# Splitting the score and projection matmuls of a first attention into four column tiles of 32

## The chip, the cores and the metric

One Trainium2 chip, of which the program uses one core. The metric is the device time of one launch in microseconds (us); the time before is the median of three runs. A group of four engines does the work: TensorE (PE, with its weight loads shown apart as PEld), VectorE (DVE), ScalarE (ACT) and GpSimd (POOL); SyncE (SP) issues transfers.

## The reference

A small language-model tower over 16 sequences of 1,024 tokens with 64 channels: a convolution over embeddings, a first attention, a mixture of experts, a second attention without softmax, and a second mixture of experts. The change touches the first attention alone:

```
q, k, v = split(layernorm(x) @ W_qkv.T)            # 8 heads of 32
gate    = sigmoid(x @ W_gate.T + b_gate)
scores  = q k^T / sqrt(32)                          # 1024 x 1024 per head
attn    = softmax(scores, axis=-1)
out     = (attn^T v) * gate
h       = x + out @ W_final.T + b_final
```

Each sequence and head has 1,024 query rows, so there are 16 x 8 x 8 blocks of 128 queries by 1,024 keys: 1,024 score units.

## The kernel before

Five engines run programs of their own and meet at semaphores. The first attention (`emit_attention0`) does one sequence (a batch) after the other. `attention_schedule()` writes one list of events per batch by hand, and each engine walks the same list and does its part. A batch has 64 units u = 0 to 63 (two groups of four heads, eight query tiles). Around unit u stand:

- **score** (L676): PE computes a 128 x 1024 block of scores into one of three PSUM slots (`ring`), as two matmuls of 96 x 128 weights by a 96 x 512 moving tile. The 96 rows are three stacked 32-row pieces (high and low halves of q and k in fp16).
- DVE takes the negative row maximum (`nmax`, L750); ACT takes exp of the slot with the sum beside it (`exps`, L798), which frees the slot. A score three ring items later waits for that slot.
- **av** (L690): ten units later PE multiplies the exps by the scaled values. Each call writes 32 PSUM partitions, so four calls (one head each) make four column tiles of 32. The operands are fp32, and the profile shows each call as two MATMUL instructions, so that the four calls of a unit read "x8". At u = 12 and 13 (and 44, 45) two quarters fall together: "x16".
- DVE also does the reciprocals (`rz`, L757), the gating (`gated`, L762), the copy of a transposed batch (`xT`, L768) and the residual addition (`h`, L776).

The tables OWN, PREV and NEXT put further items between the units: q and k at u = 10, 13 and 42, 45, the gate at 28 and 57 (all three on L706: four matmuls of 128 x 128 weights by 128 x 512), v at 24 and 52 (L713), the transposes xT at 33 (L698), the final projection `proj` at 16 and 37 (L720). Each of them takes a ring slot. q, k, v and gate are read by ACT (L807, L811, L814), xT and proj by DVE.

The first batch and the last are written out; the 14 batches between are one hardware loop, `with eng.Fori(1, NB - 1)` (L625). It makes 13 jumps back to its start. All PE semaphores are settled at the end of the body.

Of the kernel before, what the change touches and what calls it, by code (L numbers as in the profile page):

```python
# [29 lines left out]
P = 128  # L30
# [5 lines left out]
HEADS, DH = 8, 32  # L36
GROUPS, HG = 2, 4
SCALE0 = DH ** -0.5
EPS = 1e-5
HALF = 512  # L40
# [525 lines left out]
def emit_attention0(nc, h_sb, stats, ident, w):  # L566
    mean, r1, r2 = stats[:, 0, :], stats[:, 2, :], stats[:, 3, :]
    schedule = attention_schedule()
    with ExitStack() as ctx:
# [11 lines left out]
        q_st = [sb(f"q_stack{g}", [3 * DH, HG, T], F16) for g in range(GROUPS)]  # L581
        k_st = [sb(f"k_stack{g}", [3 * DH, HG, T], F16) for g in range(GROUPS)]
# [38 lines left out]
        def turns(eng, body):  # L621

            body(None, 0, schedule[0])
            body(0, 1, schedule[1])
            with eng.Fori(1, NB - 1) as b:  # L625
                body(b, b + 1, schedule[2])
            body(NB - 1, None, schedule[3])

        @block.sync
        def _(sp):  # L630
            def body(b, b_next, events):
                for e in events:
                    if e.kind[:4] not in ("high", "low_"):
                        continue
                    sp.wait_ge(split_done.sem, split_done.take())
                    if e.kind in ("high_x", "low_x"):
                        part, halves = (hi[0], (LOWER, UPPER)) if e.kind == "high_x" else (lo[0], (UPPER, LOWER))
                        sp.dma_start(n_st[halves[0], :], part[LOWER, :]).then_inc(x_stacked.sem, 16)
                        sp.dma_start(y_st[halves[1], :], part[UPPER, :]).then_inc(x_stacked.sem, 16)
                        continue  # L640
                    i = 0 if e.kind[-1] == "q" else 1
                    stack = (q_st, k_st)[i][e.n]
                    part = (hi if e.kind[:4] == "high" else lo)[i]
                    for n in {"high_q": (0, 2), "low_q": (1,), "high_k": (0, 1), "low_k": (2,)}[e.kind]:
                        for h in range(HG):
                            sp.dma_start(stack[n * DH:(n + 1) * DH, h, :],
                                         part[h * DH:(h + 1) * DH, :]).then_inc(stacked[e.n].sem, 16)
                for q in (split_done,):
                    q.settle(sp)
            turns(sp, body)  # L650

        @block.tensor
        def _(pe):
            slot_free["act"].open(pe)
            out_free.open(pe)
            w.wait(pe)
            pe.wait_ge(w_scaled.sem, w_scaled.take(2))

            def body(b, b_next, events):
                for e in events:  # L660
                    if e.kind in READER:
                        tile = ring[e.slot]
                        if e.kind == "score" and e.n % (TILES * HG) == 0:
                            stack = stacked[e.group]
                            pe.wait_ge(stack.sem, stack.take(STACK_DMAS * 16))
                        if e.kind == "xT":
                            pe.wait_ge(staged.sem, staged.take())
                        if e.kind == "proj" and e.final:
                            pe.wait_ge(out_free.sem, out_free.take())
                        if e.kind == "q" and e.n == 0:  # L670
                            pe.wait_ge(x_stacked.sem, x_stacked.take(4 * 16))
                        free = slot_free[e.slot_reader]
                        pe.wait_ge(free.sem, free.take())
                    if e.kind == "score":
                        for j in range(2):
                            last = nc.tensor.matmul(tile[:, j * HALF:(j + 1) * HALF],  # L676
                                                    q_st[e.group][:, e.head, e.tile * P:(e.tile + 1) * P],
                                                    k_st[e.group][:, e.head, j * HALF:(j + 1) * HALF],
                                                    start=True, stop=True)
                        last.then_inc(score_done.sem, 1)  # L680
                    elif e.kind == "av":
                        c, first = e.quarter, e.n % TILES == 0
                        if c == 0:
                            pe.wait_ge(vz_done.sem, vz_done.take())
                        if c == 0 and first:
                            pe.wait_ge(out_free.sem, out_free.take())
                        quarter = slice(c * T // 4, (c + 1) * T // 4)
                        for h in range(HG):

                            last = nc.tensor.matmul(outT[h * DH:(h + 1) * DH, quarter],  # L690
                                                    vz[:, e.n % EG, h * DH:(h + 1) * DH],
                                                    e_sb[:, e.n % EG, h, quarter], start=first and c % 2 == 0,
                                                    stop=e.n % TILES == TILES - 1, skip_group_check=True)
                        if c == 3:
                            last.then_inc(e_free.sem, 1)
                    elif e.kind == "xT":
                        for t in range(TILES):
                            last = nc.tensor.transpose(tile[:, t * P:(t + 1) * P], yn[:, t, :], ident[:, :])  # L698
                        last.then_inc(item_done["dve"].sem, 1)
                    elif e.kind in ("q", "k", "gate"):  # L700
                        col = e.n * P + (HEADS * DH if e.kind == "k" else 0)
                        weight, stack = (wy_hl, y_st) if e.kind == "gate" else (wn_hl, n_st)
                        for j in range(2):
                            cols = slice(j * HALF, (j + 1) * HALF)
                            for n in range(2):
                                last = nc.tensor.matmul(tile[:, cols], weight[n][:, col:col + P], stack[:, cols],  # L706
                                                        start=(n == 0), stop=(n == 1))
                        last.then_inc(item_done["act"].sem, 1)
                    elif e.kind == "v":
                        col = 2 * HEADS * DH + e.n * P  # L710
                        for t in range(TILES):
                            for n in range(2):
                                last = nc.tensor.matmul(tile[:, t * P:(t + 1) * P], n_st[:, t * P:(t + 1) * P],  # L713
                                                        wn_hl[n][:, col:col + P], start=(n == 0), stop=(n == 1))
                        last.then_inc(item_done["act"].sem, 1)
                    elif e.kind == "proj":
                        for i in range(TILES // 2):
                            t = e.n * TILES // 2 + i
                            for g in range(GROUPS):
                                last = nc.tensor.matmul(tile[:, i * D:(i + 1) * D], gated[g][:, t * P:(t + 1) * P],  # L720
                                                        w_f[:, g, :], start=(g == 0), stop=(g == 1))
                        last.then_inc(item_done["dve"].sem, 1)
                    elif e.kind == "out" and e.final:
                        pe.drain().then_inc(sums_ended.sem, 1)
                for q in (w_scaled, *slot_free.values(), out_free, vz_done, staged, x_stacked, *stacked):
                    q.settle(pe)
            turns(pe, body)

        @block.vector
# [1258 lines left out]
```

## Time and profile before

| | |
|---|---|
| median of 3 runs | 3011.26 us (3010.32 to 3012.48) |
| profiled execution | 3009.74 us, span 3007.9 us |
| PE busy | 2669.9 us (89%) |
| DVE busy | 2121.7 us (71%) |
| ACT busy | 1962.6 us (65%) |
| POOL busy | 1165.0 us (39%) |
| first attention, scores from first to last | 283.7 to 1676.2 us |

The span lies 1.84 us under the profiled execution's own time, and that lies 1.52 us under the median. Busy is the share in which an engine has an instruction running; a matmul's end is modelled, and PE's figure counts overlapping matmuls once. In the timeline rows below the columns are start (us), length (us), engine, line, operation, output and inputs, shapes and count; a bracket holds the idle time before and what ended it. A matmul's shape reads weight rows * weight columns, then the moving tile.

### The profile page before, as it was taken

The numbers are of one execution on the slowest core, as the hardware profiler recorded it, in microseconds if no ns is written. First come the engines' busy times: TensorE is split into PE (matmuls) and PEld (weight loads), VectorE is DVE, ScalarE is ACT, GpSimd is POOL, SyncE is SP. The second block draws the span as 40 slices with busy tenths as digits, with TensorE's granted clock in tenths as the row PEclk, the third lists the DMA queues.
The fourth block names the chain that finished last, engine by engine and source line by source line (L and its number), as shares of the span: only waits on it lengthen the run. The fifth ranks groups of instructions, "written<-read, shape, count | busy, mean of one in ns | idle before, by whom it ended". The sixth has DMA issues, their size and how long they took to land. (4 is left out here: it accounts for less than half of the span.)

```text
span 3007.9 us, 49452 instructions
## 1 busy us (share of the span) xinstructions
PE 2669.9 (89%) x18838; PEld 1056.3 (35%) x18838; DVE 2121.7 (71%) x2984; ACT 1962.6 (65%) x2875; POOL 1165.0 (39%) x1062
## 2 busy tenths in 40 slices
PE   6883999999999999999999589999979999999375
PEld 4441232322233232223332234444434445544221
DVE  3444989999998999899899755555544555555577
ACT  2233999999999999999999445655553344333253
POOL 5552443333244333323432244544532222221366
PEclk9995999999999999999999789999998999999697
DMA  7651211111111111111111022121210000000011
GB/s 200 176 162 29 50 44 34 49 42 40 37 49 46 32 47 42 42 34 49 49 32 40 1 65 78 57 85 57 71 43 1 0 0 0 0 0 0 11 53 49
DMA packets 87005, 142.49 MB, mean 47 GB/s; under 512 B 28257, under 2 KB 30498, under 8 KB 86946
## 3 DMA queue, kind: packets, MB, share of 16 engines
q1 hardware_dynamic: 75170, 99.74, 12.4%
q0 software_dynamic: 11776, 41.97, 4.8%
q8 instruction: 36, 0.59, 0.1%
q14 instruction: 23, 0.19, 0.0%
HBM read 78.19 MB, written 4.72 MB: 28 GB/s over the span
## 5 line engine op out<-in xcount | busy, mean ns | idle before, releaser
L750 DVE TENSOR_REDUCE nmax<-ring 128x1 f32<-128x1024 f32 x1024 | 1191.3, 1210 | 125.4 <-PE ring L676 122.5
L798 ACT ACTIVATE exps<-ring,nmax 128x1024 f32<-128x1024 f32 x1024 | 1141.0, 1115 | 112.1 <-DVE nmax L750 110.6
L676 PE MATMUL ring<-k_stack,q_stack 96*128 96x512 f16 x2048 | 624.5, 387 | 57.5 <-ACT exps L798 28.1
L690 PE MATMUL outT<-exps,vz 128*32 128x256 f32 x8192 | 640.7, 391 | 0.9 <-DVE gated L762 0.5
L832 POOL TENSOR_TENSOR vz<-v,rz 128x128 f32<-128x128 f32 x257 | 102.8, 400 | 893.3 <-DVE rz L757 829.8
L1087 ACT ACTIVATE hid<-hps,b 128x1024 f32<-128x1024 f32 x256 | 285.1, 1114 | 199.1 <-PE hps L1028 197.8
L690 PEld LDWEIGHTS outT<-exps,vz 128*32 128x32 f32 x8192 | 169.1, 108 | 418.5 <-issue 392.7
L1483 DVE TENSOR_SCALAR a<-sps 128x1024 f32<-128x1024 f32 x128 | 156.2, 1220 | 212.7 <-PE sps L1384 210.4
L1517 ACT ACTIVATE a<-a 128x1024 f32<-128x1024 f32 x128 | 135.3, 1057 | 254.8 <-DVE a L1483 254.8
L676 PEld LDWEIGHTS ring<-k_stack,q_stack 96*128 96x128 f16 x2048 | 122.7, 98 | 469.6 <-ACT exps L798 329.7
L1038 PE MATMUL yps<-hid,w 128*64 128x512 f32 x1024 | 267.0, 600 | 1.2 <-ACT hid L1087 1.2
L1395 PE MATMUL ops<-a,v 128*128 128x512 f32 x512 | 243.5, 598 | 10.4 <-ACT a L1517 9.8
L1144 POOL TENSOR_TENSOR acc<-acc,term 128x512 f32<-128x512 f32 x112 | 142.5, 1272 | 242.5 <-DVE term L1271 241.4
L1028 PE MATMUL hps<-xs,w1h 128*64 128x512 f16 x1024 | 198.3, 381 | 1.0 <-issue 0.9
L798 ACT ACTIVATION_READ_ACCUMULATOR exps<-ring,nmax 128x1 f32 x1024 | 198.2, 194 | 0.0
L1028 PE MATMUL hps<-xs,w1l 128*64 128x512 f16 x1024 | 198.1, 380 | 0.0
L1271 DVE SCALAR_TENSOR_TENSOR term<-yps,b,wb 128x512 f32<-128x512 f32 x112 | 84.0, 750 | 131.0 <-PE yps L1038 113.5
L247 POOL DMA_INDIRECT win<-in_table,idx x128 | 121.7, 951 | 85.9 <-PE psT L265 60.0
L1360 POOL TENSOR_TENSOR a_ql<-a_q,a_qh 128x1024 f16<-128x1024 f32 x16 | 42.1, 2630 | 282.8 <-DVE a_qh L1492 282.8
L265 PE MATMUL psT<-ident,win 128*128 128x128 f32 x640 | 95.0, 291 | 52.3 <-DVE winT L372 26.8
L844 POOL TENSOR_TENSOR split_lo<-split_in,split_hi 128x1024 f16<-128x1024 f32 x64 | 136.6, 2134 | 11.4 <-POOL split_hi L838 11.4
L372 DVE COPY winT<-psT 128x640 f32<-128x640 f32 x64 | 52.7, 823 | 124.1 <-PE psT L265 123.9
(247 smaller groups left out, 3539.5 us busy)
## 6 DMA issues: line engine op xcount, KB each, us to landing
wb<-m_spread SPq DMA_DIRECT2D x256, 128.0 KB, 3.0
q_stack<-split_hi SPq DMA_DIRECT2D x256, 64.0 KB, 2.0
k_stack<-split_hi SPq DMA_DIRECT2D x256, 64.0 KB, 2.0
q_stack<-split_lo SPq DMA_DIRECT2D x128, 64.0 KB, 2.0
k_stack<-split_lo SPq DMA_DIRECT2D x128, 64.0 KB, 2.0
out_h<-h SPq DMA_DIRECT2D x16, 256.0 KB
win<-in_table,idx POOLq DMA_INDIRECT x128, 3.9
n_stack<-split_hi SPq DMA_DIRECT2D x16, 128.0 KB, 2.2
```

The source lines that it names most:

```text
L676: last = nc.tensor.matmul(tile[:, j * HALF:(j + 1) * HALF], q_st[e.group][:, e.head, e.tile * P:(e.tile + 1) * P], k_st[e.group][:, e.head ...
L690: last = nc.tensor.matmul(outT[h * DH:(h + 1) * DH, quarter], vz[:, e.n % EG, h * DH:(h + 1) * DH], e_sb[:, e.n % EG, h, quarter], start=f ...
L750: nc.vector.tensor_reduce(nmax[:, e.head:e.head + 1], ring[e.slot][:, :], axis=AX.X, op=ALU.max, negate=True).then_inc(max_done.sem, 1)
L798: nc.scalar.activation(e_sb[:, k, e.head, :], tile[:, :], ACT.Exp, bias=nmax[:, e.head:e.head + 1], scale=1.0, accum_out=zsum[:, k, e.head ...
L844: nc.gpsimd.tensor_tensor(lo[i][:, :], split_in[i][:, :], hi[i][:, :], ALU.subtract).then_inc(split_done.sem, 1)
L1028: last = nc.tensor.matmul(hps[ht % 2][half, cols], w1[:, ht, half], xs[par][:, cols], start=(n == 0), stop=(n == 1), skip_group_check=True)
L1038: last = nc.tensor.matmul(yps[expert % 2][half * D:(half + 1) * D, :], w2_sb[:, ht, :], hid[ht % 2][:, half * HALF:(half + 1) * HALF], sta ...
L1087: nc.scalar.activation(hid[ht % 2][:, :], hps[ht % 2][:, :], ACT.Gelu, bias=b1_sb[:, ht:ht + 1], scale=1.0 / WS).then_inc(gelu_done.sem, 1)
L1144: step(nc.gpsimd.tensor_tensor(acc[:, :], acc[:, :], term[e % 2][:, :], ALU.add))
L1395: last = nc.tensor.matmul(ops_[:, cols], v_sb[par][:, m * P:(m + 1) * P], a_sb[m % 2][:, cols], start=(m == 0), stop=(m == TILES - 1), ski ...
L1483: nc.vector.tensor_scalar(a_sb[m % 2][:, :], sps[m % 2][:, :], 0.0, S1 ** -0.5, ALU.max, ALU.mult).then_inc(relu_done.sem, 1)
L1517: nc.scalar.activation(a_sb[m % 2][:, :], a_sb[m % 2][:, :], ACT.Square).then_inc(a_ready.sem, 1)
```

## The change

Every score matmul and every matmul of q, k and gate is cut into four, each with 32 weight columns and 32 PSUM partitions of output, and the same moving tile of 512 columns. Nothing is computed differently, and no event moves in any list.

```diff
                     if e.kind == "score":
                         for j in range(2):
-                            last = nc.tensor.matmul(tile[:, j * HALF:(j + 1) * HALF],
-                                                    q_st[e.group][:, e.head, e.tile * P:(e.tile + 1) * P],
-                                                    k_st[e.group][:, e.head, j * HALF:(j + 1) * HALF],
-                                                    start=True, stop=True)
+                            for c in range(HG):
+                                rows = slice(c * DH, (c + 1) * DH)
+                                last = nc.tensor.matmul(tile[rows, j * HALF:(j + 1) * HALF],
+                                                        q_st[e.group][:, e.head, e.tile * P + c * DH:
+                                                                      e.tile * P + (c + 1) * DH],
+                                                        k_st[e.group][:, e.head, j * HALF:(j + 1) * HALF],
+                                                        start=True, stop=True)
                         last.then_inc(score_done.sem, 1)
...
                             for n in range(2):
-                                last = nc.tensor.matmul(tile[:, cols], weight[n][:, col:col + P], stack[:, cols],
-                                                        start=(n == 0), stop=(n == 1))
+                                for c in range(HG):
+                                    rows = slice(c * DH, (c + 1) * DH)
+                                    last = nc.tensor.matmul(tile[rows, cols],
+                                                            weight[n][:, col + c * DH:col + (c + 1) * DH],
+                                                            stack[:, cols], start=(n == 0), stop=(n == 1),
+                                                            skip_group_check=True)
```

What this does to PE's program can be seen at two places. A row is a line, an operation, output and inputs, and the output's shape; "x" is a count. The first place is PE between two units with a k projection, u = 12 to 14 in the loop, before:

```order
L676 MATMUL ring<-k_stack,q_stack 128x512 x4
L690 MATMUL outT<-exps,vz 32x256 x8
L676 MATMUL ring<-k_stack,q_stack 128x512 x2
L690 MATMUL outT<-exps,vz 32x256 x8
L706 MATMUL ring<-n_stack,wn_hi 128x512
L706 MATMUL ring<-n_stack,wn_lo 128x512
L706 MATMUL ring<-n_stack,wn_hi 128x512
L706 MATMUL ring<-n_stack,wn_lo 128x512
```

and with the change:

```order
L678 MATMUL ring<-k_stack,q_stack 32x512 x16
L693 MATMUL outT<-exps,vz 32x256 x8
L678 MATMUL ring<-k_stack,q_stack 32x512 x8
L693 MATMUL outT<-exps,vz 32x256 x8
L711 MATMUL ring<-n_stack,wn_hi 32x512 x4
L711 MATMUL ring<-n_stack,wn_lo 32x512 x4
L711 MATMUL ring<-n_stack,wn_hi 32x512 x4
L711 MATMUL ring<-n_stack,wn_lo 32x512 x4
```

The order is the same; the wide matmuls have become fours, and all of this stretch now has the 32-column shape that av had alone. The second place is PE at the start of the loop body, behind the jump target, with numbered buffers, before:

```order
L690 MATMUL outT<-exps,vz 32x256 x4
L625 UNCONDITIONAL_BRANCH
L676 MATMUL ring0<-k_stack0,q_stack0 128x512 x2
L690 MATMUL outT<-exps,vz 32x256 x4
L676 MATMUL ring1<-k_stack0,q_stack0 128x512 x2
```

and with the change:

```order
L693 MATMUL outT<-exps,vz 32x256 x4
L625 UNCONDITIONAL_BRANCH
L678 MATMUL ring0<-k_stack0,q_stack0 32x512 x8
L693 MATMUL outT<-exps,vz 32x256 x4
L678 MATMUL ring1<-k_stack0,q_stack0 32x512 x8
```

A unit's two score matmuls, with a weight load each, have become eight. The items xT, v and proj keep 128 weight columns, so they now stand alone between 32-column neighbours.

## Rows read from the trace of the kernel before

**Rows 1.** Windows: the first of the 14 loop iterations; instruction counts in brackets.
```profile
core 0: us, PE busy (x) PEld busy (x) DVE busy (x) ACT busy (x) POOL busy (x), PEclk, DMA share, GB/s
369.00:456.50 87.50, 83.88 (x740) 26.08 (x736) 79.01 (x86) 81.53 (x137) 32.18 (x32) 1.00 0.18 43
```

**Rows 2.** Waits in the 13 later iterations: total us, times, longest.
```profile
ACT exps L798 <- DVE nmax L750: 79.5, 104, 1.7
DVE nmax L750 <- PE ring L676: 75.2, 91, 1.2
```

**Rows 3.** Timeline, plain units and the k item at u = 13.
```profile
733.89 0.60 PE L676 MATMUL ring<-k_stack,q_stack 96*128 96x512 f16 x2 [0.53 <-ACT exps L798]
...
734.84 2.46 DVE L750 TENSOR_REDUCE nmax<-ring 128x1 f32<-128x1024 f32 x2
735.42 0.61 PE L676 MATMUL ring<-k_stack,q_stack 96*128 96x512 f16 x2
735.96 1.07 PE L690 MATMUL outT<-exps,vz 128*32 128x256 f32 x16
736.08 1.11 ACT L798 ACTIVATE exps<-ring,nmax 128x1024 f32<-128x1024 f32 x1
736.96 0.39 PE L706 MATMUL ring<-n_stack,wn_hi 128*128 128x512 f16 x1
...
737.33 1.11 ACT L798 ACTIVATE exps<-ring,nmax 128x1024 f32<-128x1024 f32 x1
737.84 0.60 PE L676 MATMUL ring<-k_stack,q_stack 96*128 96x512 f16 x2
738.43 1.01 ACT L807 ACTIVATE split_in<-ring 128x1024 f32<-128x1024 f32 x1
738.47 1.22 DVE L750 TENSOR_REDUCE nmax<-ring 128x1 f32<-128x1024 f32 x1 [1.18 <-PE ring L676]
739.73 1.12 ACT L798 ACTIVATE exps<-ring,nmax 128x1024 f32<-128x1024 f32 x1 [0.29 <-DVE nmax L750]
```

**Rows 4.** Timeline, PE in the mixture of experts: column tiles of 64, fp32 then fp16.
```profile
1901.56 1.08 PE L1038 MATMUL yps<-hid,w 128*64 128x512 f32 x4
1902.47 0.39 PE L1028 MATMUL hps<-xs,w1h 128*64 128x512 f16 x2
1902.69 0.39 PE L1028 MATMUL hps<-xs,w1l 128*64 128x512 f16 x2
```

**Rows 5.** Timeline, behind a v item.
```profile
704.18 1.12 ACT L798 ACTIVATE exps<-ring,nmax 128x1024 f32<-128x1024 f32 x1
705.44 0.60 PE L676 MATMUL ring<-k_stack,q_stack 96*128 96x512 f16 x2
706.09 2.36 DVE L750 TENSOR_REDUCE nmax<-ring 128x1 f32<-128x1024 f32 x2 [0.81 <-PE ring L676]
706.42 1.01 ACT L811 ACTIVATE v<-ring 128x1024 f32<-128x1024 f32 x1
707.34 1.11 ACT L798 ACTIVATE exps<-ring,nmax 128x1024 f32<-128x1024 f32 x1
```

**Rows 6.** Timeline, PE's weight loads over the jump back of the loop.
```profile
718.15 0.16 PEld L690 LDWEIGHTS outT<-exps,vz 128*32 128x32 f32 x8 [0.42 <-issue]
719.27 0.13 PEld L676 LDWEIGHTS ring<-k_stack,q_stack 96*128 96x128 f16 x2 [0.96 <-PEq L66]
719.93 1.23 DVE L750 TENSOR_REDUCE nmax<-ring 128x1 f32<-128x1024 f32 x1 [0.22 <-PE ring L676]
```

**Rows 7.** DMA queues in the first loop iteration, 369 to 456.5 us: packets, MB, share.
```profile
q8 instruction: 6, 0.10, 0.5%
```

**Rows 8.** DMA queues in the 13 later iterations, 456.5 to 1593.5 us.
```profile
q1 hardware_dynamic: 34112, 47.75, 16.9%
```

**Rows 9.** The page's DMA issues: KB each, us from issue to landing.
```profile
q_stack<-split_hi SPq DMA_DIRECT2D x256, 64.0 KB, 2.0
...
win<-in_table,idx POOLq DMA_INDIRECT x128, 3.9
```

## The prediction

> **What bounds the kernel now.** I read the windows of the attention first, then the waits, then the timeline of one batch. In one loop iteration of 87.5 us PE is busy 83.88 us, ACT 81.53 and DVE 79.01 [rows 1]: three engines near full, so busy time alone does not name the bound. The waits do. In the 13 later iterations (1137 us) ACT waits 79.5 us for row maxima, and DVE waits 75.2 us for scores [rows 2]. ACT's waits are what the batch loses; DVE's count only where they reach ACT. So the question is which of DVE's waits are PE's fault.
>
> Two kinds of them exist. Behind a v item DVE waits 0.81 us, but the score it waits for started at 705.44, right behind the exp that ended at 705.30 and freed its slot, and ACT meanwhile has the v copy to do and runs on: copy at 706.42, next exp at 707.34 [rows 5]. A faster PE shortens nothing there. The same holds behind gate. Behind a k item it is different. At u = 12 to 14 PE goes without a break: scores at 733.89 and 735.42, sixteen av from 735.96, the k projection from 736.96, the next score at 737.84. DVE stands 1.18 us until 738.47, and ACT 0.29 us until 739.73 [rows 3]. There PE is late, and ACT pays.
>
> **What the cut does to PE.** Within one shape PE wastes nothing: four k matmuls take 736.96 to 737.84, 0.22 each. A score pair is two such streams, 0.44, yet av starts 0.54 behind it (735.42 to 735.96): 0.10 for the change of shape from 128 to 32 columns. Sixteen av are four groups of four; at 0.215 a group they stream 0.86 and took 1.00, so the change back costs 0.14 [rows 3]. That it is the shape and not the data type shows in the mixture of experts: four fp32 matmuls and fp16 ones behind them, both of 64 columns, follow at 0.91, which is two fp32 pairs of 0.43 and 0.05 besides, and an fp16 pair takes 0.22 for both its tiles [rows 4]. With the change score, av, q, k and gate all have 32 columns. I charge four fp16 tiles together 0.22, as four av tiles and as two fp16 tiles of 64 do. A unit of PE then costs 0.24 less, and a batch of 64 some 15 us less: 83.88 falls to about 68.5 of 87.5.
>
> **What of that reaches the end.** Term 1, the k items. The slot of the score at 737.84 was free when the exp of 736.08 ended, 737.19, and 0.15 for the signal (between the exp that ends at 704.18 + 1.12 = 705.30 and the score at 705.44 stand 0.14 [rows 5]): 737.34. PE with the change: score 733.89, av 0.43 later, 0.86 for the sixteen, score at 735.18 instead of 735.42, av, k at 736.48, next score at 737.34, just as its slot comes free [rows 3]. DVE starts at 737.97 instead of 738.47. ACT gains 0.12 ahead of it, because the second of the two maxima from 734.84 no longer waits (2.46 for two where 2.36 is usual [rows 3, 5]), and then takes k's copy 1.10 behind the exp and the next exp 0.92 behind the copy [rows 5], at 739.23 instead of 739.73. So 0.50 us per k item; there are two per batch but one in the last, 31: -15.5 us. Behind a q item ACT waits as well, but there gating comes between and DVE has no pause; it keeps its length.
>
> Term 2, the border items. xT and proj (three per batch) start up to 0.24 earlier, but now end with a change of shape of 0.10 that was not there. The bounds are -0.24 and +0.10 each, over 47 items -11 and +5 us; the two cancel nearly where DVE waits for the score behind the item, so I take 0. For v the added 0.10 lies in PE's wait for that exp's end [rows 5]; without this cover it would cost 0.1 x 31 = 3 us.
>
> Term 3, the score's own length. Eight av end 0.64 behind their start, two scores 0.60 [rows 3]: a score in eight pieces is done 0.00 to 0.04 later. At v and gate the chain exp end, score, maximum, exp is as long as ACT's copy (706.09 + 1.2 gives 707.3, the exp starts at 707.34 [rows 5]), so it counts: 62 items by 0.02, +1.3 us.
>
> Everything else is covered: of the saved 15 us per batch the rest falls into PE's waits for slots, since DVE's pace (1.22 and 1.23 a maximum) and ACT's (1.11 an exp) set the units [rows 3, 6]. POOL and SP do what they did; no transfer moves.
>
> Term 4, code loading, is what can turn the sign. The first loop iteration runs 740 matmuls and 736 weight loads, some 1,490 instructions with waits and register work [rows 1], and in it six packets of 0.10 MB in all came over the instruction queue [rows 7]: 16 KB, or about 250 instructions, a packet. In the 13 later iterations that queue has no row at all [rows 8]: the body of six packets stayed in PE's store. The change gives each of 64 scores six more matmuls and each of six projections twelve: 456 matmuls and as many loads, 912 more, a body of about 2,400 or 9 to 10 packets. Nothing in the trace shows a loop of that size. If the store no longer holds it, PE must fetch the loop's beginning anew at each of 13 jumps back. A packet itself takes 0.5% of 16 engines' 87.5 us over six, 1.2 us [rows 7]; a 64 KB transfer takes 2.0 us from issue to landing, the slowest kind 3.9 [rows 9]. A fetch asked for ahead of the jump could cost 0. I take 2.0, the nearest row for one small request with its landing. None of it is hidden: today the first weights behind the jump come at 719.27, and DVE already waits 0.22 for that score [rows 6]. 13 x 2.0 = +26 us, between 0 and 51.
>
> The Trainium skill, "Runtime: NRT & Kernel Launch", section Instruction fetch mechanics, gives PE a store of 2,048 instructions; by it 1,490 stay and 2,400 do not, which is the case I forecast. It also says there that only two pages are held and a jump outside them fetches; the trace disagrees, with 13 jumps over six packets and no packet.
>
> The other rule against this change is in "TensorE: Matmul & The Clock Gate", section Measured speedup vs span model: three column tiles gain 2.38, not 3. The av rows do not show such a loss, four tiles in 0.215. An estimate by the page: a group takes 1.26 times as long, a score 0.54 and k 1.08; the score at 737.34 moves to 737.8, term 1 shrinks to about 0.1 per item, and the sum would be some 12 us higher.
>
> **The sum.** -15.5 + 0 + 1.3 + 26 = +11.8 us on the profiled execution's 3009.74: 3021.5. The median lies 1.5 above that execution, so 3023.0 us.
>
> **The rivals.** *Kept code.* PE's store holds ten packets, and the jump costs what it does today. For it speaks that six stay without a single fetch, against it only the size, 1.6 times the largest body seen. Then terms 1 to 3 stand alone, -14.2 us, 2997.1, faster. The point that decides is the cost of a jump: above 14.2 / 13 = 1.1 us the gain is gone.
>
> *Hidden fetch.* The code is fetched anew, but asked for early or landed in about 1.2 us: 13 x 1.2 - 14.2 = +1.4 us, 3012.7, no change. For it speaks that the sequencer is ahead of the engine at the body's end; against it, that the next weights come 1.12 behind the last av already now, with nothing to fetch [rows 6].
>
> *Tiles not abreast.* If only two fp16 tiles of 32 stream at once, a score takes 0.86 and a projection 1.7: 68.5 + 64 x 0.43 + 6 x 0.86 = 101 us of PE per batch against 87.5, +216 us, 3227. The av rows and the 64-column rows speak against it; untested is only the full fp16 rate on four tiles.
>
> *Lower clock.* PE's granted clock is 1.00 in the loop [rows 1]. PE streams as many columns per unit as before, so I expect no fall; at the half level it would be worse than the last case.
>
> **How the numbers follow.** A measurement of this kernel can tell about 0.2%, 6 us. Fetch anew and slower by more than that (above 1.6 us per jump): 0.56. Hidden fetch, or kept code with poorer tiles, within 6 us: 0.14. Kept code: 0.24, faster. Tiles or clock: 0.06. So faster 0.24, same 0.14, slower 0.62. The 0.7 for a refetch is a judgement from one row: a store is finite, and 10 packets is far above the six shown. The likeliest case alone spans 3018 (1.6 per jump) to 3048 (3.9). The range has to take in kept code on the other side: 2995 to 3046, leaving out the tile case and the ends.
>
> **What would show it.** Right: instruction packets in every loop iteration, nine or ten each; a PE wait of 3 us instead of 0.96 at the jump and a DVE wait of over 2 us there; next to it ACT's 0.29 behind k gone, av 0.43 behind a score, and PE busy down by some 240 us. Wrong: no packets in later iterations, an iteration of 86.5 us and a total of 2997; or score groups 0.4 us apart; or packets, but the wait at the jump below 2 us.

## The result, and the profile after

The kernel with the change takes 3067.1 us (median of four runs, 3065.8 to 3072.5) against 3011.9 us for the kernel before beside it on the same chip (3010.3 to 3018.2). The ratio is 1.0186, with a 95% interval of 1.0173 to 1.0199: slower by 55 us. The forecast was slower by 12 us, 3023.0 us, with a range that ended at 3046.

The page of the kernel after, its busy times and its instruction queue:

```profile
PE 2596.2 (85%) x26134; PEld 1174.7 (38%) x26134; DVE 2125.0 (69%) x2984; ACT 1959.1 (64%) x2875; POOL 1164.9 (38%) x1062
...
q8 instruction: 190, 3.11, 0.4%
```

PE is busy 74 us less than the 2669.9 of before, and the span, 3064.0 us, is 56.1 us longer. The instruction queue moved 190 packets; the page of before has 36. The DMA queues of one loop iteration of the kernel after, 729.7 to 821.6 us, have the row that was missing in [rows 8]:

```profile
q8 instruction: 11, 0.18, 0.9%
```

Eleven packets of 16 KB, in every later iteration. The windows of the same iteration, and of pieces at its start:

```profile
core 0: us, PE busy (x) PEld busy (x) DVE busy (x) ACT busy (x) POOL busy (x), PEclk, DMA share, GB/s
728.30:733.20 4.90, 1.06 (x20) 0.40 (x21) 2.18 (x3) 3.42 (x6) 0.40 (x1) 0.87 0.17 44
733.20:740.00 6.80, 6.80 (x76) 3.26 (x80) 4.59 (x5) 3.46 (x6) 0.40 (x1) 0.59 0.02 5
740.00:816.00 76.00, 67.75 (x1044) 28.95 (x1040) 68.11 (x74) 70.00 (x120) 30.72 (x28) 1.00 0.18 43
729.70:821.60 91.90, 79.59 (x1192) 33.93 (x1192) 79.09 (x86) 81.08 (x137) 31.93 (x32) 0.96 0.17 42
```

Against 87.50 us [rows 1] this iteration takes 91.9. All that is lost lies in its first ten microseconds: PE stands almost 4 us, and then the granted clock is 0.59 over 6.8 us, that is, mostly the half level (1.2 of 2.4 GHz), where it was 1.00 before the change. It had fallen while PE still stood: the first window has 0.87. Behind the two it is 1.00 again. The timeline of the kernel after, over the jump back, weight loads left out but for the first:

```profile
728.32 0.61 PE L678 MATMUL ring<-k_stack,q_stack 96*32 96x512 f16 x8
...
728.76 0.61 PE L693 MATMUL outT<-exps,vz 128*32 128x256 f32 x8
...
730.52 1.11 ACT L805 ACTIVATE exps<-ring,nmax 128x1024 f32<-128x1024 f32 x1
...
733.16 0.17 PEld L678 LDWEIGHTS ring<-k_stack,q_stack 96*32 96x32 f16 x8 [4.27 <-issue]
733.19 1.05 PE L678 MATMUL ring<-k_stack,q_stack 96*32 96x512 f16 x8 [3.82 <-issue]
...
734.28 1.23 DVE L757 TENSOR_REDUCE nmax<-ring 128x1 f32<-128x1024 f32 x1 [3.80 <-PE ring L678]
...
735.54 1.11 ACT L805 ACTIVATE exps<-ring,nmax 128x1024 f32<-128x1024 f32 x1 [3.82 <-DVE nmax L757]
735.70 1.09 PE L693 MATMUL outT<-exps,vz 128*32 128x256 f32 x8
...
736.55 1.09 PE L678 MATMUL ring<-k_stack,q_stack 96*32 96x512 f16 x8
...
737.25 1.11 ACT L805 ACTIVATE exps<-ring,nmax 128x1024 f32<-128x1024 f32 x1 [0.50 <-DVE nmax L757]
...
738.95 1.12 ACT L805 ACTIVATE exps<-ring,nmax 128x1024 f32<-128x1024 f32 x1 [0.50 <-DVE nmax L757]
```

The weight loads stand 4.27 us where they stood 0.96 [rows 6]. The sequencer's branch at the end of the body (L625, PE) says how much of that is the jump; kernel before, then kernel after, times in ns as least, median and most over 14:

```profile
L625 PEldq COMPARE_BRANCH  x14: 76/208/209, 456.5 to 1593.5; - x14
```

```profile
L625 PEldq COMPARE_BRANCH  x14: 76/3438/3879, 454.0 to 1650.9; - x14
```

A jump takes 3.44 us instead of 0.21 (the least, 76 ns, is the last iteration's, which does not jump). The times of the instruction packets divide this up. In the jump read here the first packet starts 1.0 us behind the branch, takes 0.94, and the branch ends 1.4 us behind the packet's end. All 104 jumps with a fetch, in the eight kernels of this document that have them, are like it: 0.9 to 1.6 us to the packet, 0.9 to 1.4 for it, 1.3 to 1.5 behind it.

The score behind the jump runs at the half clock: eight pieces in 1.05 us instead of the 0.61 of 728.32. The three exps behind it start 1.71, 1.70 and 1.48 us apart (735.54, 737.25, 738.95, 740.43), where the kernel before has 1.13, 1.13 and 1.20. So the pause is paid for again in the units behind it.

The other side of the account is the k item. The kernel after, timeline from u = 12, the places of [rows 3]:

```profile
750.97 0.61 PE L678 MATMUL ring<-k_stack,q_stack 96*32 96x512 f16 x8
751.40 1.04 PE L693 MATMUL outT<-exps,vz 128*32 128x256 f32 x16
751.86 1.12 ACT L805 ACTIVATE exps<-ring,nmax 128x1024 f32<-128x1024 f32 x1
...
752.27 0.39 PE L711 MATMUL ring<-n_stack,wn_hi 128*32 128x512 f16 x4
752.48 0.39 PE L711 MATMUL ring<-n_stack,wn_lo 128*32 128x512 f16 x4
...
753.13 0.61 PE L678 MATMUL ring<-k_stack,q_stack 96*32 96x512 f16 x8
...
753.79 1.22 DVE L757 TENSOR_REDUCE nmax<-ring 128x1 f32<-128x1024 f32 x1 [0.83 <-PE ring L678]
754.10 1.01 ACT L814 ACTIVATE split_in<-ring 128x1024 f32<-128x1024 f32 x1
...
755.02 2.33 DVE L757 TENSOR_REDUCE nmax<-ring 128x1 f32<-128x1024 f32 x2
...
755.23 1.11 ACT L805 ACTIVATE exps<-ring,nmax 128x1024 f32<-128x1024 f32 x1
```

av follows its score at 0.43, the sixteen av take 0.87 until the next operation, k's groups of four follow at 0.21 to 0.22. The score behind k starts at 753.13, 0.15 behind the end of the exp of 751.86: it now waits for its slot, not for PE. DVE stands 0.83 instead of 1.18 us, and ACT's 0.29 in front of the last exp is gone.

The waits over the loop, to be held against [rows 2], have the jumps in them:

```profile
ACT exps L805 <- DVE nmax L757: 140.0, 114, 4.4
DVE nmax L757 <- PE ring L678: 131.7, 126, 4.4
```

**The account.** Means over ten loop iterations of the time from one exp to the next, before and after: into units 0 to 3 1.42, 1.13, 1.13, 1.20 against 5.21, 1.71, 1.71, 1.47, +5.22 us together; the two k items -0.42 and -0.45; the steps over the two proj items (u = 17 and 38) +0.07 and +0.10; over the two v items +0.03 each. Over the run: 13 x 5.22 = +67.9, 15.5 x -0.87 = -13.5, proj +2.6, v +0.9, together +58 us. The span grew by 56.1. Of the other 2 us, 0.7 were gained ahead of the attention, whose first exp starts at 285.3 instead of 286.0 us; the rest is not placed.

### The profile page after: what moved, and what is told of

Same layout as the page of the kernel before. It is cut to its first block and busy times, and to the rows that moved or that the text cites. A ratio compares the mean times of both kernels' runs of the same rounds, so it can differ in the third digit from the quotient of the medians.

```text
span 3064.0 us, 64044 instructions
## 1 busy us (share of the span) xinstructions
PE 2596.2 (85%) x26134; PEld 1174.7 (38%) x26134; DVE 2125.0 (69%) x2984; ACT 1959.1 (64%) x2875; POOL 1164.9 (38%) x1062
## 3 DMA queue, kind: packets, MB, share of 16 engines
q8 instruction: 190, 3.11, 0.4%
## 5 line engine op out<-in xcount | busy, mean ns | idle before, releaser
L678 PE MATMUL ring<-k_stack,q_stack 96*32 96x512 f16 x8192 | 654.3, 397 | 172.1 <-ACT exps L805 54.3
L693 PE MATMUL outT<-exps,vz 128*32 128x256 f32 x8192 | 627.4, 389 | 1.0 <-POOL vz L839 0.5
L678 PEld LDWEIGHTS ring<-k_stack,q_stack 96*32 96x32 f16 x8192 | 146.6, 97 | 590.4 <-ACT exps L805 422.2
L693 PEld LDWEIGHTS outT<-exps,vz 128*32 128x32 f32 x8192 | 254.8, 113 | 222.5 <-issue 22.1
L1402 PE MATMUL ops<-a,v 128*128 128x512 f32 x512 | 243.5, 598 | 10.9 <-ACT a L1524 10.2
```

What stands on the lines that cost most here:

```text
L678: last = nc.tensor.matmul(tile[rows, j * HALF:(j + 1) * HALF], q_st[e.group][:, e.head, e.tile * P + c * DH: e.tile * P + (c + 1) * DH], k ...
L1402: last = nc.tensor.matmul(ops_[:, cols], v_sb[par][:, m * P:(m + 1) * P], a_sb[m % 2][:, cols], start=(m == 0), stop=(m == TILES - 1), ski ...
```

## The experiments

The kernels below are the kernel before with a few switches: TILED lists the units whose score is cut in four, TILED_KINDS the projections, in place of "all".

```diff
+                        width = DH if e.n in TILED else P
                         for j in range(2):
-                            last = nc.tensor.matmul(tile[:, j * HALF:(j + 1) * HALF],
-                                                    q_st[e.group][:, e.head, e.tile * P:(e.tile + 1) * P],
+                            for c in range(P // width):
+                                at = e.tile * P + c * width
+                                last = nc.tensor.matmul(tile[c * width:(c + 1) * width, j * HALF:(j + 1) * HALF],
+                                                        q_st[e.group][:, e.head, at:at + width],
...
```

They were run in three groups, each beside the kernel before on its own chip (3010.8, 3012.6 and 3012.3 us). "The body" is the number of PE instructions in one loop iteration of the attention.

### The change without the jumps

TILED and TILED_KINDS are everything, as in the change, and PE alone has its 14 iterations written out; the other engines keep the loop.

```diff
-            turns(pe, body)
+            body(None, 0, schedule[0])
+            body(0, 1, schedule[1])
+            for b in range(1, NB - 1):
+                body(b, b + 1, schedule[2])
+            body(NB - 1, None, schedule[3])
```

> The changed kernel with PE's 14 loop iterations written out, so that PE makes no jump back; the other engines keep their loops. Theory A (code loading: the 13 jumps back cost 5.2 us each, 68 us, and the tiles themselves gain): no PE wait over 2 us at a batch border, granted clock 1.00 throughout the attention, about 0.9 us per batch under the kernel before, so 2993 to 3000 us. Theory B (the tiles themselves slow the attention, by crowding PE's instruction path or by a lower clock from fewer columns per instruction): stays near 3067 us.

3005.1 us, ratio 0.9981 (0.9972 to 0.9989): 62 us less than with the loop, though the instruction queue still brings 120 packets between 480 and 1600 us. Code that is only run through is fetched without a pause; what costs is to go back. Its undisturbed batches take 86.6 us. But the time lies above the range expected, some 7 us above what the k items promise, and the clock is not 1.00 throughout. The windows of two successive batches say where:

```profile
core 0: us, PE busy (x) PEld busy (x) DVE busy (x) ACT busy (x) POOL busy (x), PEclk, DMA share, GB/s
590.00:677.00 87.00, 77.95 (x1200) 32.51 (x1192) 79.12 (x86) 81.22 (x138) 31.90 (x31) 1.00 0.18 44
677.00:764.00 87.00, 76.73 (x1148) 32.53 (x1152) 75.42 (x83) 77.22 (x129) 31.90 (x31) 0.96 0.18 44
...
682.20:689.00 6.80, 6.80 (x61) 3.60 (x64) 3.72 (x5) 3.55 (x7) 1.56 (x2) 0.51 0.33 77
```

In four of the 14 batches the granted clock falls to the half level for 6.8 us at the second proj item. There is no jump there. PE had been waiting for slots in short pieces since the transposes, and once for 1.02 us. The final projection then takes 2.67 us instead of 2.00 and the steps into units 38 to 40 grow to 3.9, 1.7 and 1.7 us; they are 2.75, 1.19 and 1.13 in the kernel before and 2.85, 1.19 and 1.13 in this kernel's other batches. With the step into unit 41 that is 2.4 us in each of the four, some 10 us of the profiled execution's 3009.4. Which batches it strikes did not become clear: ten others with the same order, and in the one read beside it the same wait of 1.02 us, keep the full clock.

The one pause of PE over 1.05 us between 330 and 1,660 us, at a border of batches, is no fetch of code either: at 718.91 it waits 2.25 us for a transfer into k_stack. Here the granted clock does not fall, neither in the pause nor behind it:

```profile
718.90:721.16 2.26, 0.01 (x5) 0.00 (x1) 1.13 (x2) 2.26 (x5) 0.40 (x1) 1.00 0.12 29
721.16:723.20 2.04, 2.04 (x40) 1.09 (x44) 1.37 (x2) 0.22 (x3) 0.00 (x0) 1.00 0.00 0
723.20:730.00 6.80, 5.99 (x96) 1.98 (x88) 6.80 (x9) 6.80 (x13) 0.40 (x1) 1.00 0.01 2
```

### Only where PE is late

```diff
+TILED = (12, 13, 14, 15, 44, 45, 46, 47)
+TILED_KINDS = ("k",)
```

> Only the scores of units 12 to 15 and 44 to 47 and the k projections are cut into tiles of 32; the loop body of PE grows by 144 instructions to about 1,630. Theory A: the body stays in PE's store, no instruction packets in iterations 2 to 14, and ACT gains behind the k items what it gained in the changed kernel (0.42 and 0.45 us per batch): 0.87 x 15.5 = -13 us, 2996 to 3001 us. Theory B: a loss in proportion to the tiles, an eighth of 56 us, +5 to +8 us.

2998.2 us, 0.9959 (0.9947 to 0.9972). Eight scores and the two k projections give the whole gain: the steps over the k items are those of the full change, -0.87 us per batch, the iteration is 86.60 us, and the body has 1,632 instructions. The queue has one packet in 1,120 us, and the branch its old length; windows, DMA and branch of this kernel:

```profile
630.70:717.30 86.60, 82.56 (x808) 26.93 (x808) 78.60 (x86) 80.79 (x137) 31.87 (x32) 1.00 0.17 42
```

```profile
q8 instruction: 1, 0.02, 0.0%
```

```profile
L627 PEldq COMPARE_BRANCH  x14: 76/208/214, 457.5 to 1583.3; - x14
```

PE is busy 82.56 us here and 79.59 in the change, and the batch is shorter all the same. Nor are the undisturbed batches of the version without jumps, with all scores cut, any shorter: 86.6 us. Of what the other 56 scores free, nothing reaches the end.

### Only the scores

TILED is all units, no projection is cut. The body is 2,256.

> All scores tiled, projections left wide: body about 2,256 instructions, nearly nine packets of 256. Theory A with a store of eight packets (2,048): fetched anew at each jump, 8 to 9 packets per iteration, 13 x 5.2 = 68 us lost, 3060 to 3072 us. Theory A with a larger store: 2995 to 3003 us. Theory B: about 3060 us, but without packets.

3073.5 us, 1.0203 (1.0188 to 1.0218). The k items gain 0.24 us each instead of 0.44, and the jump costs about as in the change: the branch takes 3.38 us, the border 5.0. In the iteration read here a second pause stands behind the first, in the middle of four av (timeline of this kernel):

```profile
466.86 1.80 PE L695 MATMUL outT<-exps,vz 128*32 128x256 f32 x7
...
468.07 0.13 PEld L695 LDWEIGHTS outT<-exps,vz 128*32 128x32 f32 x1 [1.00 <-issue]
```

This is the next packet arriving late: it runs from 465.71 to 466.63, and the pause ends 1.4 us behind it, as the branches do behind theirs. All 13 iterations have this second pause, and it ends 1.2 to 1.6 us behind the end of the second packet in each.

### A pause without code

The kernel before, with 22 semaphore instructions that cancel out (0.15 us each, 3.3 us) on PE at the end of the body. Nothing grows that would have to be fetched.

```diff
                     q.settle(pe)
+                if b is not None and b_next is not None:
+                    for _ in range(11):
+                        pe.sem_inc(out_free.sem, 1)
+                        pe.sem_inc(out_free.sem, -1)
```

> The kernel before with 22 semaphore instructions (net zero) on PE at the end of every loop body, 0.15 us of sequencer time each, 3.3 us, and no code to fetch. Theory A in two parts (the jump stands 3.1 us, then PE runs some 6.8 us at half clock, which costs 1.3 us more and delays the first score by 0.45): the iteration grows by 4.5 to 5.5 us, granted clock 0.5 for some 7 us behind each border, 3070 to 3085 us. If the lower clock belongs to code fetching and not to the pause: clock stays 1.00, iteration grows by 3.1 to 3.4 us, about 3054 us.

3091.2 us, 1.027 (1.0255 to 1.0285), above the range expected; the 22 instructions stand at 15 borders, one of them in a batch that is written out. The instruction queue stays at the 36 packets of before, the branch at 0.21 us, and yet each border costs 5.5 us: steps of 5.09, 1.96, 1.80 and 1.45 into units 0 to 3. Timeline, then the windows:

```profile
745.37 0.59 PE L681 MATMUL ring<-k_stack,q_stack 96*128 96x512 f16 x2 [3.85 <-issue]
745.89 0.94 PE L695 MATMUL outT<-exps,vz 128*32 128x256 f32 x8
...
746.76 1.03 PE L681 MATMUL ring<-k_stack,q_stack 96*128 96x512 f16 x2
...
749.09 1.11 ACT L811 ACTIVATE exps<-ring,nmax 128x1024 f32<-128x1024 f32 x1 [0.63 <-DVE nmax L763]
```

```profile
core 0: us, PE busy (x) PEld busy (x) DVE busy (x) ACT busy (x) POOL busy (x), PEclk, DMA share, GB/s
746.20:749.60 3.40, 3.40 (x20) 0.46 (x12) 2.25 (x2) 1.71 (x3) 0.00 (x0) 0.51 0.00 0
```

A score pair of 0.60 takes 1.03. The lower clock needs no fetch of code; a pause of PE at this border brings it, and it adds some 2 us to the 3.3.

### How much code is too much

Three kernels with the k parts of "only where PE is late" and 16, 26 and 34 more scores, 24, 34 and 42 in all, one profiled run each; the first of them:

```diff
+TILED = (12, 13, 14, 15, 44, 45, 46, 47, 48, 49, 50, 51, 52, 53, 54, 55, 56, 57, 58, 59, 60, 61, 62, 63)
```

> 24 of 64 scores and the k projections tiled: PE's body has about 1,824 instructions, just over seven packets. Theory A with a store of about eight packets, of which one or two are filled ahead: either still no packets in iterations 2 to 14 and about 2998 us, or, if two are kept ahead, seven to eight packets each and about 3065. Without a limit on size (theory B): no packets and time rising a little with the tiles, about 3020 us.

> 34 of 64 scores and the k projections tiled: about 1,944 instructions. Theory A: the border of the store should lie between this body and 2,256, or just under this one; if kept, about 2998 us and no packets; if not, a jump of over 3 us and about 3065 us. Theory B: about 3030 us.

> 42 of 64 scores and the k projections tiled: about 2,040 instructions, eight packets. Theory A: a body of eight packets spans parts of nine and cannot stay whole in a store of eight, so packets in every iteration and 3060 to 3072 us. With a store of ten or more it would stay, but then the changed kernel's jump would be cheap too.

Bodies of 1,824, 1,944 and 2,040 instructions took 3074.3, 3074.4 and 3070.3 us. They had 109, 121 and 109 packets between 480 and 1600 us, which is nine, ten and nine in every iteration, and a branch of 3.36, 3.65 and 3.33 us. The change itself, 2,400, has 134 packets there and 3.44. So the fetch is a step: below it nothing, above it the full branch, and the number of tiles beyond does not lengthen the branch. The border as a whole costs 5.8 to 5.9 us in these three against 5.2 in the change; why it costs more with fewer tiles is not shown.

### The final projection too

The final projection is another place where DVE waits for PE. In four column tiles, with the k parts (body 1,824), and with only the scores of u = 13, 14, 45 and 46 beside the k projections (1,776):

```diff
-                                last = nc.tensor.matmul(tile[:, i * D:(i + 1) * D], gated[g][:, t * P:(t + 1) * P],
+                                for c in range(HG):
+                                    last = nc.tensor.matmul(tile[c * DH:(c + 1) * DH, i * D:(i + 1) * D],
+                                                            gated[g][:, t * P + c * DH:t * P + (c + 1) * DH],
...
```

> The local version (scores of units 12 to 15 and 44 to 47 and the k projections) and besides the final projection (proj) in four column tiles of 32: body about 1,824. The sixteen proj matmuls now stand 0.112 us apart behind 128-column fp32 weight loads, 1.86 us in all; ACT loses 1.64 us there twice a batch. If four tiles load and stream side by side, proj takes 0.9 to 1.2 us and each gap shrinks by 0.6 to 0.9: 2 x 15 x 0.75 = 22 us under the local version, 2970 to 2985 us. If the loads do not overlap: within 5 us of 2998, or slower; if the body no longer stays in the store, above 3040.

3042.5 us, 1.0099 (1.0082 to 1.0116). The code is fetched anew, branch 3.48 us. But the steps over the proj items fall from 2.85 to 2.06 and from 2.75 to 2.03 us, 1.5 us per batch, which the change had not touched.

> Final projection, both k projections and the scores of units 13, 14, 45 and 46 in tiles of 32: body about 1,776 instructions, between the 1,632 that stayed and the 1,824 that did not. Theory A, border at seven packets (1,792), one of eight being filled ahead: it stays, no packets, jump 0.2 us. Then per batch 0.8 us from the k items and 2 x 0.75 from proj (ACT's steps at u = 17 and 38 fell from 2.85 and 2.75 to 2.06 and 2.03 in the version whose body did not stay): 15 x 2.3 = 35 us under the kernel before, 2973 to 2980. If the border lies lower: packets, jumps of 3.3 us and more, 3035 to 3045.

3052.1 us, 1.0133 (1.0116 to 1.015), fetched anew as well, with a branch of 3.61 us. The expected border was too high, and the time lies above the second range too: a border costs 6.0 us here. The final projection alone, with a body of 1,680:

> Only the final projection tiled: body about 1,680 instructions. Theory A: stays in the store; the gain is that of proj alone, 2 x 0.75 x 15 = 22 us, 2985 to 2992 us.

3061.8 us, 1.0168 (1.0151 to 1.0185). This missed too. The two proj items gain their 1.5 us, but the body does not stay. The DMA queues of this kernel between 640 and 733 us, one iteration, and its branch:

```profile
q8 instruction: 9, 0.15, 0.7%
```

```profile
L627 PEldq COMPARE_BRANCH  x14: 76/3364/3784, 456.9 to 1648.8; - x14
```

At this place in the program 1,632 instructions stay and 1,680 do not. The nine packets are more than the 6.6 that 1,680 instructions fill at the 256 instructions of a packet.

### Both gains, without the jump

The k parts and the final projection, with PE's iterations written out.

> The version with k items (units 12 to 15, 44 to 47) and the final projection tiled, PE's 14 iterations written out. Theory A: without jumps the 65 us of its looped form go away: iteration of about 85.1 us, 2970 to 2978 us. If a pause of PE of its own making (final projection done sooner, PE waiting on slots) lowers the clock at u = 38, as in some batches of the fully tiled unrolled kernel, single batches are 2 us longer.

2971.9 us, 0.9867 (0.985 to 0.9883): 40 us under the kernel before, the best version found. The windows over eleven batches of this kernel:

```profile
650.00:1600.00 950.00, 907.42 (x10080) 281.89 (x10076) 879.20 (x950) 903.17 (x1522) 355.99 (x346) 1.00 0.18 45
```

The clock is 1.00 throughout. A batch takes 84.8 us, 2.7 less than before: 0.9 from the k items and 1.5 from proj; the rest, 0.3, is the step into unit 0, which is 1.13 instead of 1.42 us in most batches now that there is no jump.

### A smaller pause

As the pause without code, with 10 instructions (`range(5)`, 1.5 us), one profiled run.

> The kernel before with 10 semaphore instructions on PE at the end of the body, 1.5 us, no code to fetch. If the length of the pause decides over the clock: clock stays 1.00 and the iteration grows by 1.5 us, 3031 us. If any pause at the border lowers it: 2.5 to 3 us per iteration, 3045 us or more.

3055.0 us beside 3012.3. Timeline and windows:

```profile
735.20 0.59 PE L681 MATMUL ring<-k_stack,q_stack 96*128 96x512 f16 x2 [2.02 <-issue]
...
737.70 1.04 PE L681 MATMUL ring<-k_stack,q_stack 96*128 96x512 f16 x2
```

```profile
737.00:740.40 3.40, 3.40 (x20) 0.47 (x12) 2.50 (x4) 2.71 (x5) 0.24 (x1) 0.51 0.00 0
```

PE's pause is 2.02 us instead of the 0.51 of the kernel before, and the clock is at the half level for 3.4 us all the same, in each of the 14 iterations. The steps into units 0 to 3 are 3.11, 1.56, 1.64 and 1.56, and the iteration grows by 3.0 us for 1.5 us inserted. So a jump of 2.0 us, as the prediction took it, would by this run have cost more than 2.0. The length of the pause does not decide alone, however: the 2.25 us of the version without jumps left the clock at 1.00.

## Why the prediction missed

**What bounds the kernel, and what the cut does to PE:** right but for PE's busy time. 0.10 and 0.14 us for a change of shape are gone, four fp16 tiles of 32 stream in 0.22, and PE then waits for slots. That PE busy falls by 240 us was wrong: it fell by 74. A unit of the kernel before is 1.11 us long and busy without a break:

```profile
716.51 0.60 PE L676 MATMUL ring<-k_stack,q_stack 96*128 96x512 f16 x2
717.04 0.64 PE L690 MATMUL outT<-exps,vz 128*32 128x256 f32 x8
717.62 0.60 PE L676 MATMUL ring<-k_stack,q_stack 96*128 96x512 f16 x2
```

The kernel after shows 728.32 to 729.37, 1.05, and then a wait. The streams are 0.24 shorter, but a modelled end of 0.18 (0.61 for eight av that stream 0.43), once hidden under the next matmul, is now counted. The half clock behind the jumps adds to it. Busy time does not measure what PE could take on.

**Term 1, the k items:** right in mechanism, mis-sized by little: -0.42 and -0.45 us instead of -0.50, -13.5 us in all instead of -15.5. The kernel with the k parts alone is 12.6 us under the kernel before.

**Term 2, the border items:** taken as 0, measured +0.17 per batch at proj, +2.6 us, within its bounds. I read this as the change of shape outweighing the earlier start where the score behind it is what DVE waits for; no run tried it apart.

**Term 3:** +1.3 forecast, +0.9 measured, all of it at v and nothing at gate.

**Term 4, code loading:** this step failed, by the price of a jump. That the code would be fetched anew at 13 jumps was right, with 11 packets an iteration where nine or ten were forecast. The price was not. It was taken from a data transfer's landing, 2.0 us, and its upper bound, 3.9, from the slowest kind. The measured 5.22 us per jump are 3.23 for the branch (3.44 less 0.21), about 0.4 for the first score at the half clock, 1.43 in the three units behind it (0.58, 0.58 and 0.27), and some 0.15 that I do not place. Of the 3.2 us that the forecast lacked per jump, 1.2 are the branch, 3.23 where 2.0 were taken, and 2.0 come with the lower clock, for which the sum had no term. 13 x 5.22 is 67.9 us where 26 were forecast, beyond the bound of 51 as well. With the measured price the prediction's own sum gives -15.5 + 0 + 1.3 + 67.9 = +53.7 us, and +55 were measured.

**The rivals.** Kept code, hidden fetch and tiles not abreast did not happen. *Lower clock* was set aside because PE streams as many columns per unit as before. That asked only about the steady state. The right question was what a pause of 3 us at the jump does to the clock behind it, and that is 2 of the 5.2 us; the pause without code shows such a fall with nothing fetched. The case that was forecast brought in the case that was set aside.

The Trainium skill, "Runtime: NRT & Kernel Launch", section Instruction fetch mechanics, warns that a taken branch to code that is no longer held stalls until its page is there. The runs agree, with 3.3 to 3.9 us. Its figure for PE's store is 2,048 instructions; a body of 1,680 was already fetched anew, and of its two pages nothing is seen at 1,632, which stays. The measurement decides, and the prediction's use of 2,048 gave the right answer only because 2,400 is above both. The skill's "TensorE: Matmul & The Clock Gate", section Why this matters for your kernels, warns of idle gaps between bursts of matmuls because the clock drops to its half level. The trace of the change agrees, 0.59 over 6.8 us behind a pause of 3.82 us. This was the rule to weigh with term 4.

**What stays open.** Where exactly between 1,632 and 1,680 the border lies, and whether the place of the body against the 16 KB packets moves it. What PE does in the 1.3 to 1.5 us between the end of the packet and the end of the branch, and why nine to eleven packets come per iteration where the body fills 6.6 to 9.4. What decides whether a pause lowers the clock: 2.02 us did so at the loop's border, 2.25 us at the same border without the jump did not, and with all scores cut and no jump only some batches lose the clock at the second proj item.

## What to carry to other kernels

Before you add instructions to a hardware loop, count the body against a size that a trace has shown to stay, and price a jump back in a body that does not stay at the 5 to 6 us measured here, not at one transfer: a pause on PE costs its length, and at this border the clock behind it as well. Cut the few matmuls that another engine is waiting for, not all of their kind: eight scores of 64 and the two k projections gave all of the gain, and the other 56 brought only code. Where the body has to grow, write PE's iterations out, since code that is run straight through came without a pause.

## What the runs showed of the hardware

- A jump back costs PE 0.21 us in the bodies of up to 1,632 instructions and 3.3 to 3.9 us in the eight from 1,680 to 2,400, with no growth by size: 0.9 to 1.6 us until the first packet starts, 0.9 to 1.4 for it, 1.3 to 1.5 behind it.
- Pauses of 1.7 to 2.1 us on PE, where it had been 0.51, came with the half clock over 3.4 us in 14 iterations of 14; one of 1.91 us behind the loop did not, nor did one of 2.25 us in the version without jumps. With pauses of 3.8 to 4.4 us the half clock lasted 6.8 us in the change, begun in the pause, and 3.4 to 10.2 us with the 22 instructions, at pauses of 3.6 to 3.9. In a stretch where PE only waited in pieces of up to 1.02 us it fell as well, in four batches of 14.
- A change between 32 and 128 weight columns costs PE 0.10 us one way and 0.14 the other. Four column tiles of 32, fp16 with 512 moving columns, stream together in 0.22 us, with nothing lost.
- Sixteen fp32 matmuls of 128 x 128 weights by 64 columns, at 2.00 us, shorten the step they stand in by 0.7 to 0.8 us when cut into four column tiles each.
